# Values in three fp32r passes, and another order of work in the layer loop

## The edit

- The values of layers 1 to 5 are projected in three fp32r passes per half of the columns, all 128 tokens at once, with weights split by ScalarE and GpSimd; layer 0 stays in fp32. The state is no longer read in fp32 for them.
- The values lie in another layout: v_tile with the tokens on partitions, and SyncE copies what the attention needs on other partitions into v_even and v_moved, three or four copies for each half.
- VectorE evacuates the last queries (k = 2) in place of ScalarE.
- The first query projection waits for the state's high part, and only its third pass for the low part. Some waits of TensorE that repeat an earlier one are gone.
- The loops are cut at another place, so that unit n-1's projections of k = 2 and its values stand in the next body, and the order of the calls changes on each engine. The state keeps 4 slots in place of 13, and pT one in place of two. The key windows are no longer swapped for even windows.

```diff
+        wts |= {name: sb(whole, name, [P, 2, INNER], F32R) for name in ("vh", "vl")}
-            ("kT", ...), ("v_odd", [P, SEQ // (2 * WIN), PAIRS, VW]), ("v_even", ...),
+            ("kT", ...), ("v_tile", [P, 2, PAIRS, VW]), ("v_moved", [P, PAIRS, VW]), ("v_even", ...),
 # SyncE
-        def even_values(n):
-            sync.wait_ge(v_evac[0], n + 1)
-            sync.wait_ge(v_evac[1], n + 1)
-            ...
-            for half in range(2):
-                sync.dma_start(v_even[r, ...], v_odd[r, ...])      # two copies
+        def value_copies(n, b):
+            t, at = n % 2, DH * b
+            sync.wait_ge(v_evac[b], n + 1)
+            if n:
+                sync.wait_ge(pv_mm[1], n)
+            far = DH * (1 - b)
+            sync.dma_start(v_even[at:at + DH, 2 * t + 1, :, :], v_tile[WIN:3 * WIN, b, :, :]).then_inc(copied[t], 16)
+            sync.dma_start(v_even[at + WIN:at + DH, 2 * t, :, :], v_tile[0:WIN, b, :, :]).then_inc(copied[t], 16)
+            sync.dma_start(v_moved[at:at + DH, :, :], v_tile[far:far + DH, b, :, :]).then_inc(copied[t], 16)
+            if t == 0:
+                sync.dma_start(v_even[at:at + WIN, 2, :, :], v_tile[3 * WIN:P, b, :, :]).then_inc(copied[1], 16)
 # TensorE
-        def project_v(n, s):
-            pe.wait_ge(loaded["wv"][layer % 2], 32 * (layer // 2 + 1))
-            if n >= 2:
-                pe.wait_ge(state_ready, n - 1)
-            ...
-            for half in range(2):
-                mm = nc.tensor.matmul(proj_bank[b][64 * half:64 * half + 64, :],
-                                      xs[:, 2 * layer, t * P + 64 * s:t * P + 64 * s + 64],
-                                      wv[:, layer % 2, half * 512:(half + 1) * 512], start=True, stop=True)
+        def project_v(n, half):
+            elif t == 0:
+                pe.wait_ge(v_split_done, 2 * layer - 1 + half)
+            ...
+            if layer == 0:
+                nc.tensor.matmul(dst, shifted(0, t), wv[:, 0, c], start=True, stop=True).then_inc(v_mm[half], 1)
+                return
+            v_hi, v_lo = (w[:, layer % 2, c] for w in (vh, vl))
+            nc.tensor.matmul(dst, xh[:, t, :], v_hi, start=True, stop=False)
+            nc.tensor.matmul(dst, xh[:, t, :], v_lo, start=False, stop=False)
+            nc.tensor.matmul(dst, xl[:, t, :], v_hi, start=False, stop=True).then_inc(v_mm[half], 1)
         def project_qk(n, k):
-                pe.wait_ge(x_staged, n - 1)
+            elif k == 0:
+                pe.wait_ge(x_hi, n - 1)
             ...
             nc.tensor.matmul(dst, xh[:, n % 2, :], w_lo, start=False, stop=False)
+            if k == 0:
+                pe.wait_ge(x_staged, n - 1)
             nc.tensor.matmul(dst, xl[:, n % 2, :], w_hi, start=False, stop=True)
 # order on TensorE from the attention output to the hidden layer (m = n - 1 before, n - 2 after)
-   transpose_o(m,0) project_qk(m+1,2) transpose_o(m,1) out_proj(m,0) out_proj(m,1) project_v(m+1,1)
-   norm_centre(m) transpose_qk(m+1,1) transpose_qk(m+1,0) norm_var(m) | project_v(m+1,0) score(m+1,0)
-   ffn_gates(m) ffn_linear(m) transpose_qk(m+1,2) transpose_qk(m+1,3) ffn_out(m)
+   transpose_o(m,0) project_qk(m+1,2) transpose_o(m,1) out_proj(m,0) out_proj(m,1) project_v(m+1,0)
+   transpose_qk(m+1,1) norm_centre(m) transpose_qk(m+1,0) norm_var(m) project_v(m+1,1) score(m+1,0)
+   ffn_gates(m) ffn_linear(m) transpose_qk(m+1,3) transpose_qk(m+1,2) ffn_out(m)
 # order on ScalarE
-   evac_o(m,0) squares(m+1,3) evac_o(m,1) inverse_norms(m+1,0) squares(m+1,2) evac_v(m+1,1) norm_square(m)
-   evac_qk(m+1,1) evac_qk(m+1,0) | norm_root(m) inverse_norms(m+1,1) gelu_table evac_v(m+1,0) gelu(m)
-   evac_qk(m+1,2) evac_qk(m+1,3) exp_table exps(m+1,0)
+   evac_o(m,0) squares(m+1,3) evac_o(m,1) inverse_norms(m+1,0) squares(m+1,2) split_v_high(m+1) evac_v(m+1,0)
+   norm_square(m) evac_qk(m+1,1) evac_qk(m+1,0) norm_root(m) inverse_norms(m+1,1) gelu_table gelu(m)
+   evac_v(m+1,1) evac_qk(m+1,3) exp_table exps(m+1,0)
 # order on GpSimd
-   split_low(n,0) rope_add(n,0) rope_add(n,1) floor_sums(n,0) rope_norm(n,1) rope_norm(n,0) rope_add(n,3) |
-   floor_sums(n,1) rope_add(n,2) rope_norm(n,2) rope_norm(n,3) bias_column(n) split_low(n,1)
+   split_low(n,0) split_low(n-1,1) split_v_low(n-1) rope_add(n,0) | rope_add(n,1) floor_sums(n,0) rope_norm(n,1)
+   rope_norm(n,0) rope_add(n,3) floor_sums(n,1) rope_add(n,2) rope_norm(n,3) rope_norm(n,2) bias_column(n)
 # VectorE: order of the steps behind the norm
-   full_bias(m,0) full_bias(m,1) hidden(m) subtract(m+1,0) residual2(m)
+   full_bias(m,0) subtract(m+1,0) full_bias(m,1) hidden(m) evac_qk(m+1,2) residual2(m)
```

More of the change, by code:

```diff
@@ L47 @@
 UNITS = DEPTH * TILES
-STATES = 2 * DEPTH + 1
+STATES = 4
 VW = DH + 1
@@ L293, in mixer_sync @@
             load_raw(sync, wts, loaded, w_qk, 1, k)
+        for half in range(2):
+            load_v(sync, wts, loaded, w_v, 1, half)
     def mixer_gpsimd(pool):
@@ L300, in mixer_gpsimd @@
         nc.gpsimd.memset(xs[:, :, 0:1], 0.0).then_inc(setup, 1)
-        nc.gpsimd.memset(room["v_odd"][:, :, :, DH:VW], 1.0).then_inc(zeroed, 1)
+        nc.gpsimd.memset(room["v_tile"][:, :, :, DH:VW], 1.0).then_inc(zeroed, 1)
         nc.gpsimd.memset(room["v_even"][:, 0, :, :], 0.0).then_inc(zeroed, 1)
@@ L626, in build_layers @@
         wts[k] for k in ("wraw", "wh", "wl", "wv", "wo", "w1", "w2", "cols", "tab", "centre", "mask"))
-    qk, sqr, qT, pr, kT, v_odd, v_even, hd, ident_b, mask_b = (
-        room[k] for k in ("qk", "sqr", "qT", "pr", "kT", "v_odd", "v_even", "hd", "ident_b", "mask_b"))
+    vh, vl = wts["vh"], wts["vl"]
+    qk, sqr, qT, pr, kT, v_tile, v_moved, v_even, hd, ident_b, mask_b = (
+        room[k] for k in ("qk", "sqr", "qT", "pr", "kT", "v_tile", "v_moved", "v_even", "hd", "ident_b", "mask_b"))
     xh = sb(ctx, "xh", [P, 2, P], F32R)
@@ L687, in build_layers @@
     v_mm = sems("v_mm", 2)
+    v_split_hi = sem(ctx, "v_split_hi")
+    v_split_done = sem(ctx, "v_split_done")
     v_evac = sems("v_evac", 2)
-    ve_dma = sems("ve_dma", TILES)
+    copied = sems("copied", TILES)
     pv_mm = sems("pv_mm", 2)
@@ L728, in y, with v_halves @@
     def y(t):
-        return (proj_bank[PJ["v", UNITS - 1, 1][0]] if t == 0 else score_bank[0])[:, 0:P]
+        return (proj_bank[PJ["v", UNITS - 1, 0][0]] if t == 0 else score_bank[0])[:, 0:P]
     def shifted(state, t):
-        return xs[:, state, t * P:(t + 1) * P]
+        return xs[:, state % STATES, t * P:(t + 1) * P]
+    def v_halves(n):
+        if n // 2 + 1 >= DEPTH or n == 0:
+            return ()
+        return (0, 1) if n == 1 else (n % 2,)
     def halves(t):
@@ L766, in v_piece @@
             if layer < DEPTH:
-                if layer >= 2:
-                    sync.wait_ge(v_mm[1], 2 * (layer - 1))
+                if layer == 2:
+                    sync.wait_ge(v_mm[half], 2)
+                else:
+                    sync.wait_ge(v_split_done, 2 * (layer - 2) - 1 + half)
                 load_v(sync, wts, loaded, w_v, layer, half)
@@ L807, in layers_sync @@
         raw_piece(2, 3)
-        even_values(1)
+        value_copies(1, 1)
+        v_piece(2, 0)
+        v_piece(2, 1)
         for layer in range(1, DEPTH):
@@ L815, in layers_sync @@
             raw_piece(layer + 2, 2)
+            value_copies(n, 0)
             sync.wait_ge(qk_tr[0], n + 1)
-            v_piece(layer + 1, 0)
-            even_values(n)
+            v_piece(layer + 2, 0)
+            value_copies(n, 1)
             sync.wait_ge(qk_tr[3], n + 1)
-            v_piece(layer + 1, 1)
+            v_piece(layer + 2, 1)
             n = 2 * layer + 1
@@ L845, in split_low, with split_v_low @@
                                         ALU.subtract).then_inc(split_done[k], 1)
+        def split_v_low(n):
+            layer = n // 2 + 1
+            for half in v_halves(n):
+                pool.wait_ge(v_split_hi, 2 * layer - 1 + half)
+                c = slice(512 * half, 512 * half + 512)
+                nc.gpsimd.tensor_tensor(vl[:, layer % 2, c], wv[:, layer % 2, c], vh[:, layer % 2, c].bitcast(F32),
+                                        ALU.subtract).then_inc(v_split_done, 1)
         def rope_add(n, k):
@@ L877, in layers_gpsimd @@
             if live(n - 1):
+                rope_add(n - 1, 1)
+                floor_sums(n - 1, 0)
+                rope_norm(n - 1, 1)
+                rope_norm(n - 1, 0)
+                rope_add(n - 1, 3)
                 floor_sums(n - 1, 1)
                 rope_add(n - 1, 2)
+                rope_norm(n - 1, 3)
                 rope_norm(n - 1, 2)
-                rope_norm(n - 1, 3)
                 bias_column(n - 1)
-                split_low(n - 1, 1)
             if live(n):
                 split_low(n, 0)
+            if live(n - 1):
+                split_low(n - 1, 1)
+                split_v_low(n - 1)
+            if live(n):
                 rope_add(n, 0)
[L887 to L891, removed]
     def layers_tensor(pe):
@@ L906, in last_out @@
```

(141 more changed lines are left out.)

104 lines of the change are left out of this document (19 added, 85 removed).

## The computation

```python
def attn_layer(x, Wqkv, qs, ksc, Wo):
    qkv = x @ Wqkv                              # 128 -> 3 x 1024, 16 heads of 64
    q, k, v = split into heads
    q = l2norm(q) * qs;  k = l2norm(k) * ksc
    q, k = rotary(q, scale), rotary(k, 1 / scale)
    out = local_attention(q, k, v)              # a window sees itself and the one before it
    return out @ Wo

def ffn_layer(x, g, bln, W1, b1, W2, b2):
    xn = layernorm(x) * g + bln
    a, gate = split(xn @ W1 + b1, 2)            # 341 each
    return a * gelu(gate) @ W2 + b2
```

## Where the time went without the edit

| what | value |
|---|---|
| time, median of 3 runs | 272.24 us (271.6 to 273.12) |
| span of the profiled execution, slowest core | 268.9 us (cores: 266.8 to 268.9 us) |
| granted TensorE clock, all cores | 1.000 |
| TensorE busy | 248.3 us, 92% |
| ScalarE busy | 194.5 us, 72% |
| VectorE busy | 191.7 us, 71% |
| GpSimd busy | 149.0 us, 55% |
| chain that ended last | PE 71%, ACT 11%, issue 7%, DVE 6%, POOL 3% |

### Profiler output for the unedited kernel

One profiled execution on the slowest core, in us unless ns is written; L12 is line 12 of the kernel. 1 busy time (PEld: TensorE's weight loads), 2 busy tenths in 40 slices (PEclk: granted clock), 3 DMA queues, 4 the chain that ended last, 5 costly groups with the idle time before them and its releaser, 6 DMA issues.

```text
span 268.9 us, 10583 instructions; the slowest of 8 cores (266.8 to 268.9 us)
## 1 busy us (share of the span) xinstructions
PE 248.3 (92%) x4337; PEld 177.8 (66%) x4337; DVE 191.7 (71%) x386; ACT 194.5 (72%) x404; POOL 149.0 (55%) x171
## 2 busy tenths in 40 slices
PE   8998899989989988988989999899899899989784
PEld 3864355767677667667667677776786676767553
DVE  2799846958859768678689589597696795785433
ACT  3693547697796795895895986977977849749454
POOL 6500794765755844944936937657549267156000
PEclk9999999999999999999999999999999999999999
DMA  6995234170451551431441423501413401101200
GB/s 121 216 296 160 73 116 114 19 219 6 129 130 40 109 136 44 120 98 41 132 115 51 138 74 110 150 25 44 101 41 93 112 2 25 41 2 22 62 12 10
DMA packets 13999, 23.87 MB, mean 89 GB/s; under 512 B 2176, under 2 KB 6144, under 8 KB 13952
## 3 DMA queue, kind: packets, MB, share of 16 engines
q1 hardware_dynamic: 13808, 23.13, 33.3%
q10 hardware_dynamic: 144, 0.07, 0.1%
HBM read 17.47 MB, written 0.13 MB: 65 GB/s over the span
## 4 chain that ended last, share of the span: by engine, by line
PE 71%; ACT 11%; issue 7%; DVE 6%; POOL 3%; DVEq 0%; ACTq 0%; POOLq 0%
PE psum L976 15%; PE psum L1058 8%; PE psum L1036 8%; PE psum L965 7%; PE psum L1083 5%; PE psum L941 4%; PE psum L1009 4%; PE psum L943 3%; PE psum L942 3%; ACT L187 3%; PE psum L324 2%; PE psum L1067 2%; PE psum L938 2%; ACT kT L1226 2%; POOL qk L851 2%
## 5 line engine op out<-in xcount | busy, mean ns | idle before, releaser
L851 POOL TENSOR_TENSOR qk<-qk 128x512 f32<-128x512 f32 x48 | 61.4, 1280 | 34.1 <-DVE qk L1355 34.1
L1355 DVE TENSOR_TENSOR qk<-psum,tab 128x1024 f32<-128x1024 f32 x48 | 58.4, 1219 | 3.7 <-ACT sqr L1186 3.4
L874 POOL TENSOR_TENSOR qk<-qk,rn 128x512 f32<-128x512 f32 x48 | 49.1, 1043 | 9.0 <-ACT rn L1201 6.9
L844 POOL TENSOR_TENSOR wl<-wraw,wh 128x512 fp32r<-128x512 f32 x20 | 25.6, 1281 | 40.1 <-ACT wh L1171 40.1
L187 ACT ACT_TABLE_LOAD x29 | 37.2, 1283 | 1.7 <-PEq L1580 1.2
L1247 ACT COPY oT<-psum 128x512 f32<-128x512 f32 x24 | 14.1, 586 | 24.2 <-PE psum L976 23.6
L1186 ACT ACTIVATE sqr<-psum 128x512 f32<-128x512 f32 x48 | 28.5, 593 | 4.2 <-PE psum L943 2.3
L1362 DVE TENSOR_REDUCE ss<-sqr 128x8 f32<-128x512 f32 x48 | 31.4, 675 | 0.0
L1369 DVE TENSOR_REDUCE mx<-psum 128x8 f32<-128x512 f32 x24 | 16.6, 691 | 15.1 <-PE psum L1009 14.8
L976 PE MATMUL psum<-first,qk 128*128 128x128 f32 x192 | 26.3, 276 | 0.7 <-POOL qk L874 0.6
L965 PE MATMUL psum<-wv,xs 128*64 128x512 f32 x96 | 25.9, 617 | 0.1
(11 more groups left out here) (167 smaller groups left out, 494.0 us busy)
## 6 DMA issues: line engine op xcount, KB each, us to landing
wraw<-in_w_qk SPq DMA_DIRECT2D x24, 256.0 KB, 4.1
v_even<-v_odd SPq DMA_DIRECT2D x36, 130.0 KB, 2.4
wv<-in_w_v SPq DMA_DIRECT2D x12, 256.0 KB, 3.2
wo<-in_w_o SPq DMA_DIRECT2D x12, 256.0 KB, 3.2
w<-in_w SPq DMA_DIRECT2D x12, 170.5 KB, 3.2
w<-in_w SPq DMA_DIRECT2D x6, 192.0 KB, 2.8
v_even<-v_odd SPq DMA_DIRECT2D x12, 65.0 KB, 2.1
pr<-in_rope SPq DMA_DIRECT2D x1, 256.0 KB, 5.4
```

The source lines that it names most:

```text
L851: nc.gpsimd.tensor_tensor(c, c, s[:, :, ::-1, :], ALU.add).then_inc(rope_added[k], 1)
L874: nc.gpsimd.tensor_tensor(h, h, w, ALU.mult).then_inc(qk_done[k], 1)
L1355: nc.vector.tensor_tensor(qk[:, k, :, :].rearrange("p w (h d) -> p w h d", d=DH), src, table, ALU.mult).then_inc(roped[k], 1)
```

## Forecast, written ahead of the run

TensorE was taken to set most of a body's time, ScalarE two stretches, before the exp and the gelu. Values 4 us plus gelu 5 us made 9 us off 272.2 us: 263 us, range 256.5 to 270 us.

## On the chip

Run time went down by 1.1%.

The changed kernel took 270.39 us (median of 4 runs, 268.91 to 271.08), the kernel before beside it 272.68 us. The ratio is 0.9894, with a 95% interval of 0.986 to 0.9927: 1.1% faster, where 3.4% had been forecast, and 270.4 us lies outside 256.5 to 270 us.

The account below looks back on a forecast made before the run.

Parts of the forecast that it names:

- The copies of the values: Behind the gelu, three or four copies take about 4.6 us; 1 us late every body, filler lost too: 275 us; slower 0.06.
- The values' passes: Layers 1 to 5: three fp32r passes per half save 0.3 us twice a body, 6 us in all; 4 us kept.
- the filler: Value product filling TensorE while the residual and norm ran; part of its 6 us becomes a wait, two thirds kept.
- The gelu's earlier start: Nothing between table load and gelu: 0.57 us less before the hidden layer, at most 7 us over twelve bodies; 5 us kept.
- The last queries on VectorE: A 0.58 us evacuation leaves ScalarE ahead of the exp table; a value evacuation comes in, so nothing in sum.
- the earlier start of the first query projection and the fewer waits: Later wait for the state's low part and fewer waits: a few tenths of a us each, counted as nothing.

## Review

### Why the prediction was wrong

The forecast was 263 us, 9 us less. The measurement was 270.4 us, 1.1% less, which is 2.9 us of 272.7 us. The direction was right and the size was not. The main cause of the measured 270.4 us is the order of SyncE's queue in layer 0: with only the value copies and the weight loads issued there put in another order, the changed kernel took 264.98 us, ratio 0.9764, in place of 0.9894, so about 3.5 us of the missing 6.1 us lay there. Measured a second time, unaltered, the changed kernel gave 0.9823 and 267.09 us, so that this cost is between 1.6 and 3.5 us; the lower figure compares two chips, each by its own runs of the kernel before, and is hardly clear of the noise. The other 2.6 us are missing with the better order too: two terms of the sum were too large, and one that was counted as nothing made up for a part of that. In the second measurement they weigh more than the copies.

- **The copies of the values: the mechanism was named and put in the wrong place.** The prediction had the risk as copies issued one after another at 0.57 us and landing 2.4 us later, which makes 4.6 us, late by 1 us in every body. In the later bodies its length was about right (4.8 us from the first issue at 139.57 us to the product at 144.39 us), and the chain of waits runs through a copy at four places, but TensorE stood still for them for 0.6 us in all, in place of 1 us a body. In layer 0 the last ones took 5.86 and 6.70 us on the slowest core, among weight loads of up to 256 KB that SyncE had issued just ahead of and just behind them, with the engines 85% busy, and TensorE stood still for 5.1 us. With the copies issued ahead of the loads, those into v_moved (the values moved to the other half of the partitions) landed in 2.3 to 4.0 us on the slowest core, and TensorE waited for none on any core. The landing time that the prediction took, 2.4 us, was a median over the kernel, not that of its busiest stretch. What the runs don't show is why the wait differed so between cores: with the same order and the same times of issue one core stood still for 1.6 us and another for 5.1 us. The Trainium skill, in "DMA: Bandwidth & Descriptors", section "Issuing engines are not separate DMA queues", says that DMAs from all engines end up on the same 16 DMA engines and interleave. The times agree with that, with 5.9 and 6.7 us among loads and at most 4.0 us with the better order, each on its slowest core; here all of these DMAs come from SyncE.
- **On the slowest core the wait also cost clock, which the prediction did not have.** TensorE was busy for 1.74 us between 65 and 70 us, and its granted clock was 0.75 there and 0.57 from 70 to 75 us: mostly 1.2 in place of 2.4 GHz. The first stretch after the wait, up to the second set of products and four transposes, took 5.66 us (68.83 to 74.49 us); the same work from 144.39 us took 0.86 + 0.58 + 0.23 + 0.23 + 0.24 + 0.86 + 0.59 = 3.59 us, the last term being the length of four transposes at full clock. So 2.1 us more. The Trainium skill, in "TensorE: Matmul & The Clock Gate", section "What's actually happening", says that a gate sets this clock by how busy TensorE has recently been; the fall behind the wait agrees. In this execution it was this core's alone: on the other seven, which stood still for 0.3 to 3.0 us in layer 0, the clock was 1.00 from 60 to 80 us, as it was on all eight once the copies were issued ahead of the loads.
- **Eight cores: the metric takes the worst.** In one execution one core reached the output projection of unit 2 at 94.07 us and another at 87.40 us; with the copies issued ahead of the loads it was 86.31 us. Before, all cores ended within 2.1 us; after, 6.7 us apart. The prediction worked with one core's chain and gave the spread no term.
- **The values' passes: the cut was right, its worth was too large.** Three passes took 0.69 us in place of 1.01 us, as forecast. Of 6 us in all, 4 us were kept. On top of the better order of the copies (264.98 us), one more pass of 0.23 us a unit in the first half cost nothing (264.96 us), and in the second half 2.0 us (266.95 us). So of the two halves only the second, ahead of the scores, shortened the body (one pass of the loop). Its 0.32 us a unit is worth some 2.8 us by that, an estimate: 2.0 us x 0.32 / 0.23. The first half only made TensorE wait longer for GpSimd's normalised keys and queries. The idea that part of the filler turns into a wait was right, the share was about half rather than a third.
- **The gelu's earlier start: too large.** 5 us were kept for it. With the evacuation put back between the table load and the gelu the kernel took 266.83 us in place of 264.98 us, 1.9 us more. It moved a body by 0.33 of 0.59 us. The waits say why: TensorE stood still for the hidden layer in 5 of 10 bodies with the earlier gelu, and in all 10 with the later one, so that in half of them a part of the gain fell into slack.
- **The last queries on VectorE: missed the other way.** The prediction counted them as nothing, since a value evacuation takes their place on ScalarE. Putting them back there, with the better order of the copies, gave 268.35 us, a ratio of 0.9875 to the kernel before in place of 0.9764: 1.1%, about 3 us, across two chips. The trace shows the 0.61 us in the chain, ahead of the exp table load. From the gelu's table load to the exp, ScalarE had two evacuations of queries and keys and one of values before, and has two in all after: the value evacuation that comes in behind the gelu had stood in that stretch already, ahead of it. So the exp starts an evacuation earlier as well as the gelu, and the prediction counted only the gelu.
- **The sum.** 1.9, 3.0 and 2.8 us make 7.7 us, against 6.5 us that the kernel gained with the copies ahead of the loads (271.52 - 264.98). They needn't add up exactly, as each was measured alone and two of them shorten the same stretch of ScalarE. Against the 9 us forecast, the values gave 1.2 us less, the gelu 3.1 us less and the queries 3.0 us more. What the earlier start of the first query projection and the fewer waits are worth was not tried.

### What to carry to other kernels

A small copy that the path waits for should be issued ahead of the weight loads that nobody waits for yet. Here the loads were also held until it had landed, which was not tried by itself. Look for this in the first layers, where the loads of the next ones come at once. Before a saving is counted on any engine, look at what ends the next wait: the same 0.23 us was worth nothing ahead of a wait for GpSimd and nearly all of itself ahead of the scores. And on eight cores read all of the spans: the time is that of the slowest, and one late core can hide most of what the others gained.

### What the runs showed of the hardware that was not expected

- The same 130 KB copy within on-chip memory took from 2.3 to 7.6 us from issue to landing; the longest times are those of layer 0 among weight loads, with the engines 85% busy.
- How long it took differed from core to core of one execution: TensorE's wait for the copies in layer 0 ranged from 0.3 us on the quickest core to 5.1 us on the slowest.
- One wait had a second price: after TensorE had been busy for 1.74 of the 5 us from 65 to 70 us, its passes took 0.43 in place of 0.23 us, and that cost 2.1 us beside the wait itself.
- The clock also fell elsewhere once the change was in. With the copies ahead of the loads, three of the eight cores had a granted clock of 0.66 from 245 to 250 us, and the body there took 18.5 us on them, where it took 17.8 us on the others. No core of the kernel before had such a stretch.
